# Text layers: the first feed-forward matrix as three fp32r products of split operands

## Chip, cores and metric

The kernel runs on one core of one Trainium2 chip. The metric is the device time of one execution in microseconds; the median of three runs is given, and one further execution was taken with the hardware profiler.

## The reference, cut to what matters

The model has a stage for image tokens, a text encoder of four layers, an attention stage over both, and a mixture of eight experts. The change is in the text encoder: 8 batches of 128 tokens, width D = 256, 16 heads, a feed-forward block with M = 1024 hidden units.

```python
def _block(h, p):
    wq, wk, wv, wc, w1, bb1, w2, bb2, gg1, e1, gg2, e2 = p
    ...
    Q, K, V = (heads(wq), heads(wk), heads(wv))
    scores = jnp.einsum('bhqk,bhlk->bhql', Q, K) / np.sqrt(KD).astype(np.float32)
    attn = jax.nn.softmax(scores, axis=-1)
    out = jnp.einsum('bhql,bhlv->bhqv', attn, V)
    out = out.transpose(0, 2, 1, 3).reshape(B, n, d) @ wc
    h = _layernorm(h + out, gg1, e1)
    ff = jax.nn.relu(h @ w1 + bb1) @ w2 + bb2
    return _layernorm(h + ff, gg2, e2)
```

## The kernel before

The program has four phases, one after the other: `tok_phase` (image tokens), `txt_phase` (text), `mid_phase` (attention and routing) and `expert_phase`. Each engine has its own instruction stream, written out by hand in order, and the streams are tied together by semaphores alone: `wait_ge` stands in the stream and holds everything behind it on that engine.

**Steps.** The text phase has eight steps t, two per layer: a step takes four of the eight batches (j = 0 to 3) through one layer. Even steps are the first of their layer (`w_of(t)` picks one of two sets of weight tiles by layer). The step's TensorE stream (from line 697) interleaves two things: the attention of step t, in eight slots sl = 0 to 7 (two per batch), and the feed-forward block of step u = t - 1, which fills the places where the attention waits for other engines.

**A slot.** VectorE takes the row maxima of the scores (`row_max`, line 906: one reduction and two small instructions), TensorE transposes them (`shift_columns`, line 602), ScalarE copies them out (`shift_out`, line 794), TensorE computes the scores by key with the maxima subtracted (`slot`, line 606, which also holds the next slot's scores and the previous slot's products with the values), and ScalarE takes the exponentials (`exps`). `slot(t, sl)` issues the scores of slot sl + 1, on which `row_max(t, sl + 1)` waits.

**After two slots** a batch's heads are complete: `heads_out` (VectorE, line 915), `out_project` (TensorE, line 646), `residual1` and `norm1` (VectorE, lines 935 and 943), `h1_columns` (TensorE, line 653: two transposes into columns 256 to 511 of PSUM bank BE; `out_project` writes columns 0 to 255 of the same bank) and `h1_out` (ScalarE, line 806), which copies the transposed rows to `h1T`. `out_project(t, j)` waits for `h1_out(t, j - 1)`.

**The feed-forward block.** `up(t, m)` (line 659), for m = 0 to 7, multiplies 128 columns of the first matrix with `h1T` (512 columns: four batches of 128 tokens): two fp32 matmuls of 128x128 by 128x512, accumulated in a PSUM bank. In the trace each fp32 matmul is two records, so a block is four. `relu(t, m)` (ScalarE, line 810) takes it out. `down` multiplies with the second matrix, `residual2` and `norm2` follow on VectorE. In step t the blocks up(u, 0) and up(u, 1) stand before slot 0, up(u, 2) and (u, 3) behind it, (u, 4) before slot 1, (u, 5) and (u, 6) behind it and (u, 7) before slot 2. `up(u, 0)` waits for the four `h1_out` of its step; the last `h1_columns(t, 3)` stands at the very end of the step's stream, behind the first scores of the next step. The blocks of step 7 have no next step and stand alone at the end.

**VectorE's order** in a step (from line 968) puts row_max(t, 6), residual1(t, 1), norm2(u, 1), residual2(u, 3), norm1(t, 1), row_max(t, 7), norm2(u, 2), norm2(u, 3), heads_out(t, 2) and so on, up to row_max(t + 1, 0), k_out(t + 1, 1) and k_plain(t + 1, 1).

**Weights.** SyncE's queue (SP) loads a layer's weights in 12 DMAs (`load_text_layer`, line 164) into one of two sets; the first two layers during `tok_phase`, layers 2 and 3 when the layer two before is through. The attention stage's weights (`load_attn`, line 179, 13 DMAs into the tile `shared`) are issued as the first thing in the text phase.

**The splits that exist already.** The expert phase computes its matrices as three fp32r products of a high and a low part each (L1773, L1788). The high part is a copy to fp32r (ScalarE, L1815), the low part the difference (VectorE, L1870), 128x512 elements at a time.

Of the kernel before, what the change touches and what calls it, by code (L numbers as in the profile page):

```python
# [4 lines left out]
F32 = mybir.dt.float32  # L5
# [9 lines left out]
P = 128  # L15
B, F, L_TOK, HT = 8, 64, 256, 4
D = 256
# [45 lines left out]
def program(nc, a, out):  # L63
    with ExitStack() as ctx:
# [62 lines left out]
        def shared(mem, *shape):  # L127
            return mem.enter_context(nc.sbuf_tensor(*shape))
        cut, at = {}, 0
        for name, dims in (("W", (DC, 4, D)), ("WKA", (DC, D)), ("WQA", (DC, D)), ("BI", (4, D)), ("BKA", (D,)), ("COL", (3, DC))):  # L130
# [6 lines left out]
            if len(dims) == 2:  # L137
# [1 line left out]
            cut[name] = view  # L139
            at += size  # L140
        s["attn_w"] = cut
        s["txt_w"] = [dict(qkv=shared(txt_mem, f"w_qkv{p}", [P, DC, 3, D], F32), wc=shared(txt_mem, f"w_c{p}", [P, DC, D], F32), w1=shared(txt_mem, f"w_1{p}", [P, DC, M], F32),
                           w2=shared(txt_mem, f"w_2{p}", [P, MC, D], F32), vec=shared(txt_mem, f"w_vec{p}", [P, 5, D], F32), b1=shared(txt_mem, f"w_b1{p}", [P, MC], F32)) for p in range(2)]
        for f, made in built:
            if f is mid_phase:
                txt_mem.close()
# [17 lines left out]
def load_text_layer(sp, s, lay, p):  # L164
    a, w, done = s["a"], s["txt_w"][p], s["txt_phase"][f"w_loaded{p}"]

    def at(n):
        return a["L0_txt_" + n]
    for i, n in enumerate(("Wq", "Wk", "Wv")):
        sp.dma_start(w["qkv"][:, :, i, :], at(n)[bass.ds(lay, 1)].rearrange("o (c p) n -> p (o c) n", p=P)).then_inc(done, 16)  # L170
    sp.dma_start(w["wc"][:], at("Wc")[bass.ds(lay, 1)].rearrange("o (c p) n -> p (o c) n", p=P)).then_inc(done, 16)
    sp.dma_start(w["w1"][:], at("W1")[bass.ds(lay, 1)].rearrange("o (c p) n -> p (o c) n", p=P)).then_inc(done, 16)
    sp.dma_start(w["w2"][:], at("W2")[bass.ds(lay, 1)].rearrange("o (c p) n -> p (o c) n", p=P)).then_inc(done, 16)
    for i, n in enumerate(("b2", "g1", "be1", "g2", "be2")):
        sp.dma_start(w["vec"][:, i, :], at(n)[bass.ds(lay, 1), :].to_broadcast([P, D])).then_inc(done, 16)
    sp.dma_start(w["b1"][:], at("b1")[bass.ds(lay, 1), :].rearrange("o (c p) -> p (o c)", p=P), allow_slow_non_contiguous=True).then_inc(done, 16)


def load_attn(sp, s):
# [18 lines left out]
def tok_phase(s, made):  # L198
# [32 lines left out]
    with blk:  # L231
        @blk.sync
        def _(sp):
            def batch_in(t):
                if t >= 2:
                    sp.wait_ge(g["proj_done"], START + 2 * t - 2)
                sp.dma_start(X1[0:F, t % 2, :], x[t]).then_inc(g[f"x_loaded{t % 2}"], 16)

            for i, n in enumerate(("L0_tok_Wq_w", "L0_tok_Wk_w", "L0_tok_Wv_w")):
                sp.dma_start(wraw[:, i, :], a[n]).then_inc(g["tw_load"], 16)  # L240
            for i, n in enumerate(("L0_tok_Wq_b", "L0_tok_Wk_b", "L0_tok_Wv_b")):
                sp.dma_start(WT[F:F + 1, :, i * F:(i + 1) * F], a[n].rearrange("(o h n) -> o h n", o=1, h=1).to_broadcast([1, HT, F])).then_inc(g["tb_load"], 16)
# [8 lines left out]
            for p in range(2):  # L251
                load_text_layer(sp, s, p, p)

        @blk.gpsimd
        def _(pool):
# [178 lines left out]
def txt_phase(s, made):  # L434
    sem = s["sem"]
    if made is None:
        names = ["ids_loaded", "ids_chain", "ids_ready", "sw_emb", "emb_ready", "w_loaded0", "w_loaded1", "aids_ready", "ones_set",
                 "h_tr", "ht_done", "qk_mm", "q_done", "q2_done", "k_done", "k2_done", "v_mm", "v_done", "s_mm", "shift_done", "shift_tr", "shiftT_done", "strips_mm",
                 "st_mm", "exp_done", "pv_mm", "heads_read", "heads_done", "wc_mm", "z1_done", "var1_done", "rstd1_done", "h1_done", "h1b_done",
                 "h1_tr", "h1t_done", "ff1_mm", "ff1_done", "ff2_mm", "z2_done", "var2_done", "rstd2_done", "txt_out",  # L440
                 "txt_chain", "txt_waited"]
# [4 lines left out]
    NS = 8  # L446
    STEPS = 2 * LAYERS
    W = s["txt_w"]
    identB = sb("ident_bf", [P, P], BF16)
# [14 lines left out]
    OT = sb("heads_outT", [P, DC, P])  # L464
    Z = sb("z1", [P, G, D])
    H1B = sb("h1_b2", [P, 2, G, D])
    h1T = sb("h1T", [P, DC, G * P])
    F1T = sb("ff1T", [P, MC, G * P])
    ST = sb("txt_st", [P, 2, G, 6])
    MV = sb("txt_mv", [P, 2, G, 2])  # L470
# [9 lines left out]
    def w_of(t):  # L480
        return W[(t // 2) % 2]

    def weights_in(eng, t):
        if t % 2 == 0:
            lay = t // 2
            eng.wait_ge(g[f"w_loaded{lay % 2}"], START + 192 * (lay // 2) + 192)

    blk = nc.Block()
    with blk:
        @blk.sync  # L490
        def _(sp):
            load_attn(sp, s)
            for lay in range(2, LAYERS):
                sp.wait_ge(g["txt_out"], START + G * (2 * lay - 2))
                load_text_layer(sp, s, lay, lay % 2)

        @blk.gpsimd
        def _(pool):
# [37 lines left out]
        def _(pe):  # L536
# [108 lines left out]

            def out_project(t, j):
                pe.wait_ge(g["heads_done"], START + G * t + j + 1)
                pe.wait_ge(g["h1t_done"], START + G * t + j)
                for c in range(DC):
                    last = nc.tensor.matmul(ps[:, BE, 0:D], OT[:, c, :], w_of(t)["wc"][:, c, :], start=(c == 0), stop=(c == DC - 1))  # L650
                last.then_inc(g["wc_mm"], 1)
# [7 lines left out]
            def up(t, m):  # L659
                if t < 0:  # L660
                    return
                if m < 2:
                    pe.wait_ge(g["q2_done"], START + 2 * (t + 1) + m + 1 if t + 1 < STEPS else START + 2 * STEPS)
                if m == 0:
                    pe.wait_ge(g["h1t_done"], START + G * t + G)
                if m >= 2:
                    pe.wait_ge(g["ff1_done"], START + MC * t + m - 1)
                for c in range(DC):
                    last = nc.tensor.matmul(ps[:, BD[m % 2], :], w_of(t)["w1"][:, c, m * P:(m + 1) * P], h1T[:, c, :], start=(c == 0), stop=(c == DC - 1))  # L669
                last.then_inc(g["ff1_mm"], 1)  # L670

            def down(t, j, part):
# [103 lines left out]
        def _(act):  # L776
# [28 lines left out]

            def h1_out(t, j):
                act.wait_ge(g["h1_tr"], START + G * t + j + 1)
                nc.scalar.activation(h1T[:, :, j * P:(j + 1) * P], ps[:, BE, D:2 * D].rearrange("p (c l) -> p c l", c=DC), ACT.Copy).then_inc(g["h1t_done"], 1)  # L808

            def relu(t, m):  # L810
                if t < 0:
# [12 lines left out]
            for t in range(STEPS):  # L824
# [20 lines left out]

                shift_out(t, 3)
                exps(t, 3)

                shift_out(t, 4)
                exps(t, 4)  # L850

                shift_out(t, 5)
                h1_out(t, 0)
                exps(t, 5)

                shift_out(t, 6)
                exps(t, 6)
                if more:
                    h_out(t + 1, 0)
                    h_out(t + 1, 1)  # L860
# [24 lines left out]
        def _(dve):  # L885
# [29 lines left out]
            def heads_out(t, j):  # L915
# [5 lines left out]
                dve.wait_ge(g["wc_mm"], START + G * t + j)  # L921
                nc.vector.transpose(OT[:].rearrange("p c l -> p (c l)"), T2[:].rearrange("p a k -> p (a k)")).then_inc(g["heads_done"], 1)

            def stats(z, i, j, t, count):
                ch.link(nc.vector.bn_stats(ST[:, i, j, :], z))
                dve.sem_inc(g["txt_waited"], 1)
                ch.link(nc.vector.bn_aggr(MV[:, i, j, :], ST[:, i, j, :]))
                nc.vector.tensor_scalar(out=VE[:, i, j:j + 1], in0=MV[:, i, j, 1:2], scalar1=EPS, scalar2=None, op0=ALU.add).then_inc(g[count], 1)
# [39 lines left out]
            for t in range(STEPS):  # L968
# [22 lines left out]
                residual2(u, 3)
# [955 lines left out]
```

## Time and profile before

| | |
|---|---|
| median of 3 runs | 1462.6 us (1461.27 to 1467.95) |
| profiled execution | 1470.9 us |
| its span (first to last instruction) | 1468.9 us |
| mean granted TensorE clock | 0.917 |
| TensorE busy, matmul / weight load | 1241.9 / 859.3 us |
| VectorE, ScalarE, GpSimd busy | 769.7, 509.2, 246.7 us |

Engines are PE (TensorE matmul), PEld (its weight load), DVE (VectorE), ACT (ScalarE), POOL (GpSimd) and SP (SyncE). "L669" is line 669 of the kernel. A timeline row has the start, the time that the merged instructions take, the engine, the line, the operation, output and inputs, the shape and the count; in brackets the idle time of the engine ahead of it and what ended it. The end of a matmul is modelled and overlaps the next one's start, so the distance between starts is the pace.

### The profile page before, as it was taken

Reading aid. Unit: us, or ns where it says so; the run is one execution under the profiler, and the core shown is the slowest. Engines: PE = TensorE matmul, PEld = TensorE weight load, DVE = VectorE, ACT = ScalarE, POOL = GpSimd, SP = SyncE. Lnnn points to the kernel's source line nnn. Section 1 sums busy time; section 2 is a strip of 40 time slices with the busy share of each in tenths; the row PEclk is TensorE's granted clock in tenths of the full one; section 3 lists DMA queues with packets and bytes.
Section 4 is the critical chain, followed back from the end, with each engine's and each line's share of the span. In section 5 each row is a group of like instructions: output and inputs, shape, how many; then the busy total and the mean of one; then the engine's idle time right before and its main releaser. Section 6 shows DMA issues by size and latency. Waiting matters only on the chain. (4 is left out here: it accounts for less than half of the span.)

```text
span 1468.9 us, 19388 instructions
## 1 busy us (share of the span) xinstructions
PE 1241.9 (85%) x7198; PEld 859.3 (59%) x7198; DVE 769.7 (52%) x1935; ACT 509.2 (35%) x1121; POOL 246.7 (17%) x248
## 2 busy tenths in 40 slices
PE   5885789898989999998859989885189999999991
PEld 3653345555646464645524545453179999999991
DVE  2786364746556574747263554554245645545530
ACT  1111234334343434342114434331053543544520
POOL 2000010101011010101110003212402222323332
PEclk9896789999999999998869999996589999999996
DMA  3163000003000300000042001011224345344324
GB/s 80 29 183 90 4 2 1 1 1 105 1 1 1 105 1 1 1 1 1 1 180 103 19 11 55 33 36 41 82 67 102 68 104 109 67 105 88 74 25 102
DMA packets 57724, 76.39 MB, mean 52 GB/s; under 512 B 11360, under 2 KB 51552, under 8 KB 57056
## 3 DMA queue, kind: packets, MB, share of 16 engines
q1 hardware_dynamic: 44080, 57.94, 13.1%
q0 software_dynamic: 11904, 15.31, 6.2%
q10 hardware_dynamic: 1648, 1.90, 0.4%
q8 instruction: 58, 0.95, 0.3%
q14 instruction: 34, 0.28, 0.1%
HBM read 49.62 MB, written 28.66 MB: 53 GB/s over the span
## 5 line engine op out<-in xcount | busy, mean ns | idle before, releaser
L1748 POOL DMA_INDIRECT mixed_rows<-shared,token_of x64 | 105.0, 1640 | 294.3 <-DMA mixed_rows<-shared,token_of 190.0
L909 DVE TENSOR_REDUCE neg_max<-banks 128x8 f32<-128x1024 f32 x64 | 78.2, 1222 | 138.3 <-PE banks L573 138.3
L1788 PE MATMUL banks<-w_proj_hi,gelu_hi 128*120 128x256 f32 x512 | 144.2, 282 | 1.3 <-DVE shared L1842 1.3
L1788 PE MATMUL banks<-w_proj_hi,gelu_lo 128*120 128x256 f32 x512 | 143.2, 280 | 0.0
L1788 PE MATMUL banks<-w_proj_lo,gelu_hi 128*120 128x256 f32 x512 | 142.8, 279 | 0.0
L1876 DVE TENSOR_TENSOR gelu_lo<-gelu_raw,gelu_hi 128x480 fp32r<-128x480 f32 x128 | 84.3, 659 | 88.5 <-ACT gelu_hi L1825 88.5
L1823 ACT ACTIVATE gelu_raw<-banks 128x480 f32<-128x480 f32 x128 | 71.5, 559 | 167.1 <-issue 159.2
L804 ACT ACTIVATE probsT<-banks 128x512 f32<-128x512 f32 x128 | 69.5, 595 | 162.6 <-PE banks L599 162.6
L669 PE MATMUL banks<-h1T,w 128*128 128x512 f32 x256 | 119.4, 611 | 4.5 <-ACT h1T L808 4.5
L680 PE MATMUL banks<-w,ff1T 128*128 128x256 f32 x512 | 120.2, 384 | 0.0
L680 PEld LDWEIGHTS banks<-w,ff1T 128*128 128x128 f32 x512 | 93.9, 190 | 17.8 <-issue 4.9
L1773 PE MATMUL banks<-x_expertT_hi,w_fc_hi 128*128 128x480 f32 x256 | 98.8, 386 | 5.4 <-issue 5.4
L594 PE MATMUL banks<-qT_masked,kT 32*128 32x256 f32 x512 | 95.9, 452 | 6.1 <-ACT shiftT L797 4.4
L1773 PE MATMUL banks<-x_expertT_hi,w_fc_lo 128*128 128x480 f32 x256 | 99.3, 388 | 0.0
L1221 PE MATMUL banks<-shared,a_gT 128*128 128x512 f32 x192 | 99.2, 641 | 0.0
L1773 PE MATMUL banks<-x_expertT_lo,w_fc_hi 128*128 128x480 f32 x256 | 98.7, 385 | 0.0
L573 PE MATMUL banks<-kT_masked,qT 32*128 32x256 f32 x512 | 95.4, 450 | 0.5
L1788 PEld LDWEIGHTS banks<-w_proj_hi,gelu_hi 128*120 128x120 f32 x512 | 92.9, 181 | 1.5 <-DVE shared L1842 1.5
L1788 PEld LDWEIGHTS banks<-w_proj_hi,gelu_lo 128*120 128x120 f32 x512 | 93.0, 182 | 0.0
L1788 PEld LDWEIGHTS banks<-w_proj_lo,gelu_hi 128*120 128x120 f32 x512 | 92.9, 181 | 0.0
L669 PEld LDWEIGHTS banks<-h1T,w 128*128 128x128 f32 x256 | 45.8, 192 | 59.3 <-issue 59.3
L1825 ACT ACTIVATE gelu_hi<-gelu_raw 128x480 fp32r<-128x480 f32 x128 | 77.5, 606 | 4.1
(238 smaller groups left out, 2251.6 us busy)
## 6 DMA issues: line engine op xcount, KB each, us to landing
w<-in_L_txt_W SPq DMA_DIRECT2D x8, 1024.0 KB, 8.3
w_raw<-in_L_ffn_c_fc SPq DMA_DIRECT2D x8, 1024.0 KB, 6.8
w_raw<-in_L_ffn_c_proj SPq DMA_DIRECT2D x8, 1024.0 KB, 8.4
dispatched<-zero_rows SPq DMA_DIRECT2D x4, 1950.0 KB, 12.6
shared<-dispatched SPq DMA_DIRECT2D x16, 487.5 KB, 4.7
mixed_rows<-hidden SPq DMA_DIRECT2D x24, 128.0 KB, 1.8
tok_x<-in_x SPq DMA_DIRECT2D x8, 256.0 KB, 3.7
out<-mixed_rows SPq DMA_DIRECT2D x2, 768.0 KB, 7.3
```

The costliest lines, as they stand in the source:

```text
L573: return nc.tensor.matmul(ps[:, BA + i % 2, (i // 2) * 256:(i // 2 + 1) * 256], QT[r:r + 32, c, j * P:(j + 1) * P], K2[r:r + 32, c, j, :, ...
L594: nc.tensor.matmul(ps[:, BB + i % 2, (i // 2) * 256:(i // 2 + 1) * 256], KT[r:r + 32, c, j * P:(j + 1) * P], Q2[r:r + 32, c, j, :, :].rear ...
L669: last = nc.tensor.matmul(ps[:, BD[m % 2], :], w_of(t)["w1"][:, c, m * P:(m + 1) * P], h1T[:, c, :], start=(c == 0), stop=(c == DC - 1))
L680: last = nc.tensor.matmul(ps[:, BD[j % 2], 0:D], F1T[:, m, j * P:(j + 1) * P], w_of(t)["w2"][:, m, :], start=(m == 0), stop=(m == MC - 1))
L909: ch.link(nc.vector.tensor_reduce(out=NM[:], in_=ps[:, BA:BA + 2, :].rearrange("p b (i l) -> p (b i) l", i=4), op=ALU.max, axis=AX.X, nega ...
L1221: last = nc.tensor.matmul(ps[:, bank, :], GT[:, j, c, :], W[:, c, 2 * i:2 * i + 2, :].rearrange("p i n -> p (i n)"), start=False, stop=(c ...
L1748: pool.indirect_dma_start(out=s["acc"], out_offset=bass.IndirectOffsetOnAxis(ap=TI[:, n % RING, t:t + 1], axis=0), in_=YO[:, n % 2, t, :], ...
L1773: last = nc.tensor.matmul(ps[:, FCB[m % 4], 0:HALF], FC[e % 2][x][:, c, m * P:(m + 1) * P], XT[y][:, h, c, :], start=((c, x, y) == (0, 0, ...
L1788: last = nc.tensor.matmul(ps[0:CT, 5 + t % 2, 0:D], GH[x][:, h, m, t * CT:(t + 1) * CT], PJ[e % 2][y][:, m, :], start=((m, x, y) == (0, 0, ...
L1823: nc.scalar.activation(G4[:, m % 4, :], ps[:, FCB[m % 4], 0:HALF], ACT.Gelu).then_inc(g["gelu_done"], 1)
L1825: nc.scalar.activation(GH[0][:, h, m, :], G4[:, m % 4, :], ACT.Copy).then_inc(g["g_hi"], 1)
L1876: nc.vector.tensor_tensor(out=GH[1][:, n % 2, m, :], in0=G4[:, m % 4, :], in1=GH[0][:, n % 2, m, :].bitcast(F32), op=ALU.subtract).then_in ...
```

## The change

In the text phase the first feed-forward matrix is computed as three fp32r products: with both operands split in a high part (rounded to fp32r) and a low part (the rest), high x high, high x low and low x high, for each of the two row blocks: six matmuls in a block of `up` where there were two fp32 ones.

- The first matrix is taken out of the layer's two sets of tiles and its load out of `load_text_layer`. It is loaded by itself (`load_text_w1`) into the tile `shared`, and split during the layer's first step into two tiles, in four pieces of 128x512: ScalarE writes the high part (`w1_high`, behind `exps` of slots 3 to 6), VectorE the low part (`w1_low`).
- `h1_out` writes the high part of `h1T`; a new VectorE instruction `h1_low` per batch subtracts it from PSUM and writes the low part. `out_project(t, j)` and `up(t, 0)` now wait for `h1_low`; `up(t, 0)` also waits for the layer's four pieces.
- SP's stream in the text phase: for each further layer the first matrix's load (behind the four pieces of the layer before) and the other weights of the layer after; `load_attn` comes last, behind the last layer's pieces.

```diff
-        s["txt_w"] = [dict(..., w1=shared(txt_mem, f"w_1{p}", [P, DC, M], F32), ...) for p in range(2)]
+        s["txt_w1"] = dict(raw=s["shared"][:, 0:DC * M], parts=[shared(txt_mem, f"w_1_{y}", [P, DC * M], F32R) for y in ("hi", "lo")])
...
-    sp.dma_start(w["w1"][:], at("W1")[bass.ds(lay, 1)].rearrange("o (c p) n -> p (o c) n", p=P)).then_inc(done, 16)
+def load_text_w1(sp, s, lay):
+    sp.dma_start(s["txt_w1"]["raw"].rearrange("p (c n) -> p c n", c=DC), s["a"]["L0_txt_W1"][lay].rearrange("(c p) n -> p c n", p=P)).then_inc(s["txt_phase"]["w1_loaded"], 16)
...
+            for lay in range(1, LAYERS):
+                sp.wait_ge(g["w1_split"], START + 4 * lay)
+                load_text_w1(sp, s, lay)
+                if lay + 1 < LAYERS:
+                    sp.wait_ge(g["txt_out"], START + G * 2 * lay)
+                    load_text_layer(sp, s, lay + 1, (lay + 1) % 2)
+            sp.wait_ge(g["w1_split"], START + 4 * LAYERS)
             load_attn(sp, s)
-            for lay in range(2, LAYERS):
-                sp.wait_ge(g["txt_out"], START + G * (2 * lay - 2))
-                load_text_layer(sp, s, lay, lay % 2)
...
             def out_project(t, j):
                 pe.wait_ge(g["heads_done"], START + G * t + j + 1)
-                pe.wait_ge(g["h1t_done"], START + G * t + j)
+                pe.wait_ge(g["h1l_done"], START + G * t + j)
...
                 if m == 0:
-                    pe.wait_ge(g["h1t_done"], START + G * t + G)
+                    pe.wait_ge(g["h1l_done"], START + G * t + G)
+                    pe.wait_ge(g["w1_split"], START + 4 * (t // 2) + 4)
...
                 for c in range(DC):
-                    last = nc.tensor.matmul(ps[:, BD[m % 2], :], w_of(t)["w1"][:, c, m * P:(m + 1) * P], h1T[:, c, :], start=(c == 0), stop=(c == DC - 1))
+                    for x, y in PAIRS:
+                        last = nc.tensor.matmul(ps[:, BD[m % 2], :], W1P[x][:, c, m * P:(m + 1) * P], h1T[y][:, c, :],
+                                                start=((c, x, y) == (0, 0, 0)), stop=((c, x) == (DC - 1, 1)))
...
+            def w1_high(lay, i):
+                cols = slice(i * FW, (i + 1) * FW)
+                if i == 0:
+                    act.wait_ge(g["w1_loaded"], START + 16 * lay + 16)
+                    act.wait_ge(g["ff1_mm"], START + MC * 2 * lay)
+                nc.scalar.activation(W1[0][:, cols], w1_raw[:, cols], ACT.Copy).then_inc(g["w1_hi"], 1)
...
+            def h1_low(t, j):
+                dve.wait_ge(g["h1t_done"], START + G * t + j + 1)
+                if t > 0 and j == 0:
+                    dve.wait_ge(g["ff1_mm"], START + MC * t)
+                nc.vector.tensor_tensor(out=h1T[1][:, :, j * P:(j + 1) * P], in0=ps[:, BE, D:2 * D].rearrange("p (c l) -> p c l", c=DC),
+                                        in1=h1T[0][:, :, j * P:(j + 1) * P].bitcast(F32), op=ALU.subtract).then_inc(g["h1l_done"], 1)
+
+            def w1_low(lay, i):
+                cols = slice(i * FW, (i + 1) * FW)
+                dve.wait_ge(g["w1_hi"], START + 4 * lay + i + 1)
+                nc.vector.tensor_tensor(out=W1[1][:, cols], in0=w1_raw[:, cols], in1=W1[0][:, cols].bitcast(F32), op=ALU.subtract).then_inc(g["w1_split"], 1)
...
                 norm1(t, 0)
+                first, lay = t % 2 == 0, t // 2
+                if first:
+                    w1_low(lay, 0)
 
                 row_max(t, 5)
+                if first:
+                    w1_low(lay, 1)
                 heads_out(t, 1)
...
                 row_max(t, 6)
+                h1_low(t, 0)
                 residual1(t, 1)
...
                 norm2(u, 3)
+                h1_low(t, 1)
                 heads_out(t, 2)
+                if first:
+                    w1_low(lay, 2)
                 residual1(t, 2)
...
                     k_out(t + 1, 0)
+                h1_low(t, 2)
                 residual1(t, 3)
                 if more:
                     k_plain(t + 1, 0)
+                if first:
+                    w1_low(lay, 3)
                 norm1(t, 3)
                 if more:
                     row_max(t + 1, 0)
+                h1_low(t, 3)
+                if more:
                     k_out(t + 1, 1)
```

## Rows read from the trace of the kernel before

**Rows 1.** The page, part 1: busy time, share of the span, instructions.

```profile
PE 1241.9 (85%) x7198; PEld 859.3 (59%) x7198; DVE 769.7 (52%) x1935; ACT 509.2 (35%) x1121; POOL 246.7 (17%) x248
```

**Rows 2.** Waits of TensorE, 222 to 638 us: us in total, times, longest.

```profile
PE banks L604 <- DVE shift_parts L913: 11.7, 12, 1.6
PE banks L642 <- DVE heads_raw L917: 6.2, 6, 1.0
PE banks L669 <- ACT h1T L808: 4.0, 7, 0.6
PE banks L563 <- ACT v_ones L783: 2.8, 6, 0.5
```

**Rows 3.** Timeline, TensorE: the first block in steps 3, 4, 6 and 7.

```profile
359.58 1.95 PE L669 MATMUL banks<-h1T,w 128*128 128x512 f32 x4 [0.56 <-ACT h1T L808]
...
429.99 1.96 PE L669 MATMUL banks<-h1T,w 128*128 128x512 f32 x4 [0.56 <-ACT h1T L808]
...
567.45 1.96 PE L669 MATMUL banks<-h1T,w 128*128 128x512 f32 x4 [0.57 <-ACT h1T L808]
...
637.80 1.96 PE L669 MATMUL banks<-h1T,w 128*128 128x512 f32 x4 [0.56 <-ACT h1T L808]
```

**Rows 4.** Timeline, TensorE's weight loads: first and last of 26 in a row.

```profile
710.09 0.19 PEld L669 LDWEIGHTS banks<-h1T,w 128*128 128x128 f32 x1 [0.24 <-issue]
...
720.82 0.19 PEld L669 LDWEIGHTS banks<-h1T,w 128*128 128x128 f32 x1 [0.24 <-issue]
```

**Rows 5.** Timeline, expert stage, first and last of 38; line L1773's loads (min/median/max ns).

```profile
1159.66 0.38 PE L1773 MATMUL banks<-x_expertT_lo,w_fc_hi 128*128 128x480 f32 x1
...
1167.74 0.38 PE L1773 MATMUL banks<-x_expertT_hi,w_fc_lo 128*128 128x480 f32 x1
...
L1773 PEld LDWEIGHTS banks<-x_expertT_hi,w_fc_hi x256: 186/188/334, 1069.4 to 1414.7; 128*128 128x128 f32 x128
```

**Rows 6.** Groups by line and shape: busy us, mean ns | idle before, releaser.

```profile
L953 DVE TENSOR_TENSOR h_b<-banks,h_b 128x256 f32<-128x256 f32 x32 | 13.5, 423 | 42.6 <-PE banks L680 42.6
...
L1870 DVE TENSOR_TENSOR w_fc_lo<-w_raw,w_fc_hi 128x512 fp32r<-128x512 f32 x28 | 19.2, 687 | 2.1 <-ACT w_fc_hi L1815 2.1
...
L1815 ACT ACTIVATE w_fc_hi<-w_raw 128x512 fp32r<-128x512 f32 x28 | 17.3, 617 | 2.1 <-DMA w_raw<-in_L_ffn_c_fc 2.1
```

**Rows 7.** Timeline, step 4: out_project(1) on TensorE; end of row_max(6), residual1(1) on VectorE.

```profile
469.38 1.13 PE L650 MATMUL banks<-w_c,heads_outT 128*128 128x256 f32 x4
...
470.89 0.18 DVE L913 TENSOR_TENSOR shift_parts<-neg_max,shift_parts 128x8 bf16<-128x8 f32 x1
470.97 0.42 DVE L939 TENSOR_TENSOR z<-banks,hidden 128x256 f32<-128x256 f32 x1
```

**Rows 8.** Timeline, end of step 3: h1_out(3) on ScalarE, end of the next row_max(0) on VectorE.

```profile
429.46 0.38 ACT L808 ACTIVATE h1T<-banks 128x256 f32<-128x256 f32 x1 [0.40 <-PE banks L656]
...
430.57 0.18 DVE L913 TENSOR_TENSOR shift_parts<-neg_max,shift_parts 128x8 bf16<-128x8 f32 x1
```

**Rows 9.** Timeline, TensorE, slot 7 of step 4.

```profile
478.37 0.23 PE L604 MATMUL banks<-ident_bf,shift_parts 128*128 128x128 bf16 x1 [1.64 <-DVE shift_parts L913]
...
481.48 0.64 PE L642 MATMUL banks<-probsT,v_ones 128*32 128x128 f32 x16 [1.04 <-DVE heads_raw L917]
```

**Rows 10.** Timeline, TensorE: out_project(3) of step 7.

```profile
699.56 2.05 PE L650 MATMUL banks<-w_c,heads_outT 128*128 128x256 f32 x4 [0.57 <-ACT h1T L808]
```

**Rows 11.** Timeline, step 0: out_project(1) on TensorE, end of row_max(6) on VectorE.

```profile
196.04 1.79 PE L650 MATMUL banks<-w_c,heads_outT 128*128 128x256 f32 x4
...
197.40 0.18 DVE L913 TENSOR_TENSOR shift_parts<-neg_max,shift_parts 128x8 bf16<-128x8 f32 x1
```

**Rows 12.** Timeline, TensorE: the eight blocks of step 7.

```profile
706.35 15.49 PE L669 MATMUL banks<-h1T,w 128*128 128x512 f32 x32 [0.56 <-ACT h1T L808]
```

**Rows 13.** Windows: busy us of PE, PEld, DVE, ACT, POOL, granted clock, DMA share, GB/s.

```profile
410.00:415.00 5.00, 3.96 (x32) 2.95 (x31) 2.13 (x5) 1.57 (x4) 0.00 (x0) 0.75 0.00 0
```

**Rows 14.** The page, part 6: DMA issues, KB each, median us to landing.

```profile
w<-in_L_txt_W SPq DMA_DIRECT2D x8, 1024.0 KB, 8.3
```

More of the change, by code:

```diff
@@ L141, in program @@
         s["attn_w"] = cut
-        s["txt_w"] = [dict(qkv=shared(txt_mem, f"w_qkv{p}", [P, DC, 3, D], F32), wc=shared(txt_mem, f"w_c{p}", [P, DC, D], F32), w1=shared(txt_mem, f"w_1{p}", [P, DC, M], F32),
-                           w2=shared(txt_mem, f"w_2{p}", [P, MC, D], F32), vec=shared(txt_mem, f"w_vec{p}", [P, 5, D], F32), b1=shared(txt_mem, f"w_b1{p}", [P, MC], F32)) for p in range(2)]
+        s["txt_w"] = [dict(qkv=shared(txt_mem, f"w_qkv{p}", [P, DC, 3, D], F32), wc=shared(txt_mem, f"w_c{p}", [P, DC, D], F32), w2=shared(txt_mem, f"w_2{p}", [P, MC, D], F32), vec=shared(txt_mem, f"w_vec{p}", [P, 5, D], F32), b1=shared(txt_mem, f"w_b1{p}", [P, MC], F32)) for p in range(2)]
+        s["txt_w1"] = dict(raw=s["shared"][:, 0:DC * M], parts=[shared(txt_mem, f"w_1_{y}", [P, DC * M], F32R) for y in ("hi", "lo")])
         for f, made in built:
@@ L250, in _ @@
                 batch_in(t)
-            for p in range(2):
-                load_text_layer(sp, s, p, p)
+            load_text_layer(sp, s, 0, 0)
+            load_text_w1(sp, s, 0)
+            load_text_layer(sp, s, 1, 1)
         @blk.gpsimd
@@ L446, in txt_phase @@
     NS = 8
+    PAIRS = ((0, 0), (0, 1), (1, 0))
+    FW = DC * M // 4
+    w1_raw = s["txt_w1"]["raw"]
+    W1 = s["txt_w1"]["parts"]
+    W1P = [v[:].rearrange("p (c n) -> p c n", c=DC) for v in W1]
     STEPS = 2 * LAYERS
@@ L466, in txt_phase @@
     H1B = sb("h1_b2", [P, 2, G, D])
-    h1T = sb("h1T", [P, DC, G * P])
+    h1T = [sb(f"h1T_{x}", [P, DC, G * P], F32R) for x in ("hi", "lo")]
     F1T = sb("ff1T", [P, MC, G * P])
@@ L485, in weights_in @@
             lay = t // 2
-            eng.wait_ge(g[f"w_loaded{lay % 2}"], START + 192 * (lay // 2) + 192)
+            eng.wait_ge(g[f"w_loaded{lay % 2}"], START + 176 * (lay // 2) + 176)
     blk = nc.Block()
@@ L807, in h1_out @@
                 act.wait_ge(g["h1_tr"], START + G * t + j + 1)
-                nc.scalar.activation(h1T[:, :, j * P:(j + 1) * P], ps[:, BE, D:2 * D].rearrange("p (c l) -> p c l", c=DC), ACT.Copy).then_inc(g["h1t_done"], 1)
+                nc.scalar.activation(h1T[0][:, :, j * P:(j + 1) * P], ps[:, BE, D:2 * D].rearrange("p (c l) -> p c l", c=DC), ACT.Copy).then_inc(g["h1t_done"], 1)
+            def w1_high(lay, i):
[4 more added lines that the diff above has]
+                nc.scalar.activation(W1[0][:, cols], w1_raw[:, cols], ACT.Copy).then_inc(g["w1_hi"], 1)
             def relu(t, m):
@@ L847, in _ @@
                 exps(t, 3)
+                if t % 2 == 0:
+                    w1_high(t // 2, 0)
                 shift_out(t, 4)
                 exps(t, 4)
+                if t % 2 == 0:
+                    w1_high(t // 2, 1)
                 shift_out(t, 5)
@@ L854, in _ @@
                 exps(t, 5)
+                if t % 2 == 0:
+                    w1_high(t // 2, 2)
                 shift_out(t, 6)
                 exps(t, 6)
+                if t % 2 == 0:
+                    w1_high(t // 2, 3)
                 if more:
```

1 line of the change is left out of this document (added).

## The prediction

> **What bounds the kernel now.** I read the page first: TensorE is busy for 85% of the span [rows 1], and the change lies in the text stage with its eight steps, so the rest of the reading was done there. The view of waits for TensorE over six whole text steps (222 to 638 us) shows four waits worth naming, 24.7 us of 416 [rows 2]: TensorE bounds these steps, and what it waits for is mostly VectorE. The timeline gives the length of a step, from one first block of the first feed-forward matrix to the next: steps 4 and 5 together take 137.46 us, 68.73 each, step 3 takes 70.41 and step 6 takes 70.35 [rows 3]. So a product that gets shorter shortens the step, unless VectorE's work, which the change adds to, is late instead. That is the question: in such a step the gain is about 2.5 us, and any new wait of TensorE is paid in full.
>
> **The gain.** One of the 64 blocks (eight steps, eight blocks of 128 hidden units) is now two fp32 products, four matmul records. In the stretch of blocks alone at the end, 26 weight loads start between 710.09 and 720.82, 0.429 us apart [rows 4], so a block takes 4 x 0.429 = 1.72 us. After the change it is six fp32r products. Their nearest rows are the expert stage's products of the same kind with 480 columns: 38 of them start between 1159.66 and 1167.74, 0.2184 us apart [rows 5]. For 512 columns I scale to 0.233, so a block takes 1.40 us and saves 0.32; 64 blocks save 20.4 us. Bounds: the distance unscaled (0.218; saves 0.41 a block) and the duration that the same rows show, 0.38 us, as the pace (costs 0.71 a block). I take the pace of starts, because the columns of successive products overlap in the row.
>
> The Trainium skill (TensorE: Matmul & The Clock Gate, "Back-to-back issue gap") puts the distance of isolated matmuls at N/2.4 + 2.5 ns, 215.8 ns for 512 columns; by it, as an estimate, a block would take 1.29 us and my sum below would be about 6 us smaller. For 480 columns that rule says 202.5 ns where this trace has 218.4, so the row decides.
>
> **What is added, step by step.** New on VectorE: four `h1_low` per step (the nearest row is a 128x256 addition out of PSUM, 423 ns), and in every even step four `w1_low` (128x512, 687 ns in the expert stage) [rows 6]. A VectorE instruction starts about 0.08 us ahead of its neighbour's end [rows 7], so on a full queue they cost 0.34 and 0.61. New on ScalarE: four `w1_high` per even step, 617 ns [rows 6]; ScalarE waits for TensorE's next slot behind each of them, so I cost them at nothing (if that cover fails, up to 0.6 each). `h1_out` keeps its size.
>
> I follow TensorE's lateness through an odd step, against the step of before.
>
> 1. The seam. Block 0 waited for `h1_out(3)`: ScalarE ends at 429.84, TensorE starts at 429.99 [rows 3, 8]. Now it waits for `h1_low(3)`, which stands in VectorE's queue behind `row_max` of the next step, whose last piece ends at 430.75 [rows 8]. 430.75 + 0.34 + 0.15 for the hand-over gives 431.24: **+1.25**. Behind the waiting block stand the first shift transpose and slot 0, which then are late by as much; `k_out` and `k_plain` come 0.34 later, with room.
> 2. The blocks: 8 x 0.32 = **-2.55**, which leaves -1.3. All eight lie in slots 0 to 2 on a TensorE without idle time, so they count in full.
> 3. `out_project(1)`. It starts at 469.38, right behind slot 5 [rows 7]. Now it waits for `h1_low(0)`, queued behind `row_max(6)`; that ends at 471.07 [rows 7]. Its VectorE chain hangs on TensorE's slots and moves by the same -1.3: 471.07 + 0.34 + 0.15 - 1.3 = 470.26, so the balance is **+0.9**: a new idle of about 2.2 us. `residual1(1)`, `norm2`, the last `residual2`, `norm1` and `row_max(7)` come behind it on VectorE, and TensorE already waits 1.64 us for that last one [rows 9], so nothing is given back.
> 4. `h1_low(1)` stands ahead of `heads_out(2)`, for which TensorE already waits 1.04 us [rows 9]: **+0.34**. `h1_low(2)` falls where VectorE waits for TensorE; I take 0 (bounds 0 and 0.5).
>
> An odd step is thus 1.25 us longer. In an even step `w1_low(0)` and `w1_low(1)` stand on the same VectorE chain ahead of `row_max(6)`: 2 x 0.61 more, 2.45; the other two pieces fall into VectorE's idle time. Steps 1 to 6: 3 x 1.25 + 3 x 2.45 = 11.1. Step 7 has no next step: 0.9 + 0.34, and twice `h1_low` in a bare chain, where `out_project(3)` and the last block 0 now wait 0.57 and 0.56 for `h1_out` [rows 10, 12] and get 0.49 more each: 2.2. Step 0 has no blocks: `out_project(1)` waits from 196.04 until about 198.0, of which some 0.65 comes back because its four matmuls then run at the full clock (1.79 us there, 1.13 in step 4 [rows 7]), and 0.45 for item 4: 1.8 [rows 11]. The last eight blocks stand alone for 15.49 us [rows 12]. Their 32 records at 0.429 are 13.7; the other 1.8 I take for a slow clock at their start and the end of the last one, and keep. 48 products at 0.233 are 11.2, with the 1.8 it is 13.0: -2.5. **Sum of the schedule: 11.1 + 2.2 + 1.8 - 2.5 = +12.6.**
>
> The clock. In step 3 the granted clock averages 0.75 between 410 and 415 us [rows 13], behind slot 7 with its two waits, and this step and step 6 are 1.65 longer than 4 and 5 [rows 3]. I read this as a fall to the lower of the two levels (1.2 GHz) for a moment in two of six steps, behind idle of 1.64 and 1.04. The change adds an idle of 2.2 (odd) to 2.8 (even) behind slot 5, longer than either. Bounds: no more falls, or one in both places of every step and in steps 0 and 7, 12 more. I take 4 more, since the new gap is longer than those that brought the clock down in a third of the steps: 4 x 1.65 = **+6.6**. Together +19.2.
>
> The weights' way. Each layer's first matrix is loaded by itself once the pieces before it are split, a step (69 us) ahead of its use, with 8.3 us to land [rows 14]; SP's queue issues one DMA less in each layer's batch and one more between. The attention weights' 13 issues move from the text stage's start to behind the last split, late in step 6; step 7 and the last blocks cover them. Cost 0; without that cover, about the 8.3 of such a landing.
>
> The profiled execution took 1470.9 us (span 1468.9), 8.3 above the median of 1462.6; the sum is against it, 1490.1, and I put it on the median: **1482**.
>
> **The rivals.**
> - Schedule without more clock falls: +12.6, 1475. For it: steps 4 and 5 had none, with the same waits. Chance 0.13.
> - Falls everywhere, 12 more: +32, 1495. For it: step 7's longer waits are followed by the lower clock. Chance 0.12.
> - No new wait at `out_project(1)`, because VectorE reaches `h1_low(0)` before slot 5 ends: then an odd step is -0.96 and an even one about -0.36, in all about -6, 1457, which is no change. Against it: `row_max(6)` needs a product of slot 5 itself. Chance 0.12.
> - The other side: the added work finds cover everywhere and the blocks give their 20.4 us: 1442. It is decided at block 0 and `out_project(1)`: VectorE's wait for TensorE ahead of `row_max` of the next step, 1.5 us, would have to take `h1_low(3)`, which stands behind it. Chance 0.05.
> - The change does not shorten the products: the weight loads (188 ns) come in line with the columns, 0.188 + 0.233 each, 2.53 us a block, 0.81 more than now instead of 0.32 less: +72, 1547. Against it: the loads in the expert stage last 188 ns while products follow each other every 218 [rows 5]. Chance 0.03. The Trainium skill (the same page, Part 3, "What overlaps and what doesn't") says that a weight load overlaps running matmuls only where the row groups differ; the 218 ns speak against it here.
>
> **How the numbers follow.** My case has 0.55. A measurement of this kernel tells about 0.5%, 7.3 us, from no change. Faster: 0.05. Same: the rival without the new wait, 0.12. Slower: 0.55 + 0.13 + 0.12 + 0.03 = 0.83. The range takes in my case with the bounds of the clock term and a schedule some 9 us cheaper (a faster product, a smaller hand-over): 1466 to 1496, 0.80 of the chance.
>
> **What would show it.** Right: a block's products start 0.22 to 0.24 us apart; `out_project` (L650 now) has a wait of about 2 us on VectorE's low half of h1T once per step, block 0 one of about 1.8; steps 70 (odd) and 71 us (even) where the clock holds. Wrong: steps shorter than 68.7, no idle ahead of `out_project(1)`, or the half clock in no more places than before.

## The result, and the profile after

The changed kernel takes 1504.6 us (median of four runs, 1498.3 to 1506.1) against 1464.7 before (median of four; the three that the prediction had gave 1462.6): a ratio of 1.026, 95% interval 1.024 to 1.029. That is slower, as forecast, but 40 us where 19 were forecast, and outside the range. The profiled execution took 1506.1 us with a span of 1503.9, 35.0 more than the span before.

All of it lies in the text stage, whose end (the last instruction of its last `norm2`) moves from 739.6 to 774.7 us; behind it the two profiled executions take 729.3 and 729.2 us. The page's first line, which answers to [rows 1], shows TensorE busy for hardly longer in a span that is 35 us longer:

```profile
PE 1244.5 (83%) x7326; PEld 894.4 (59%) x7326; DVE 790.3 (53%) x1983; ACT 518.0 (34%) x1137; POOL 249.8 (17%) x248
```

The waits of TensorE over the same six steps, now 226.81 to 671.42 us (us in total, times, longest), answer to [rows 2]:

```profile
PE banks L664 <- DVE h1T_lo L960: 14.3, 6, 2.7
PE banks L618 <- DVE shift_parts L945: 13.5, 12, 1.6
PE banks L685 <- ACT qT_masked L808: 10.5, 6, 1.8
PE banks L656 <- DVE heads_raw L949: 8.2, 6, 1.4
PE banks L577 <- ACT v_ones L800: 2.8, 6, 0.5
```

L664 is `out_project`, L685 the blocks, L618 the shift transposes, L656 the value products. New is the first row, 2.4 us a step. Block 0 waits 1.75 a step instead of 0.56; the row names the masked q, but ahead of step 4 that copy ends at 449.19 and `h1_low(3)` at 449.26, and in the run e4 below, where block 0 starts without `h1_low(3)`, 0.52 is left: it is `h1_low(3)` that it waits for. The step in the timeline of TensorE, from step 3's `out_project(1)` (odd) to step 4's (even) and step 4's slot 7:

```profile
415.01 1.10 PE L664 MATMUL banks<-w_c,heads_outT 128*128 128x256 f32 x4 [2.08 <-DVE h1T_lo L960]
...
449.36 0.47 PE L685 MATMUL banks<-h1T_hi,w_hi 128*128 128x512 f32 x1 [1.75 <-ACT qT_masked L808]
...
491.18 1.77 PE L664 MATMUL banks<-w_c,heads_outT 128*128 128x256 f32 x4 [2.69 <-DVE h1T_lo L960]
...
501.82 0.23 PE L618 MATMUL banks<-ident_bf,shift_parts 128*128 128x128 bf16 x1 [1.64 <-DVE shift_parts L945]
...
505.25 0.64 PE L656 MATMUL banks<-probsT,v_ones 128*32 128x128 f32 x16 [1.37 <-DVE heads_raw L949]
```

The waits in brackets are 2.08 and 2.69 where the prediction had 2.2 and 2.8, 1.75 where it had about 1.8, and the last two of [rows 9] are 1.64 as before and 1.37 instead of 1.04, which is 0.33 more, where the prediction had 0.34 for `h1_low(1)`. The last `row_max(6)` instruction and `h1_low(0)` on VectorE in step 4, which hold `out_project(1)` up:

```profile
490.53 0.18 DVE L945 TENSOR_TENSOR shift_parts<-neg_max,shift_parts 128x8 bf16<-128x8 f32 x1
490.61 0.42 DVE L960 TENSOR_TENSOR h1T_lo<-banks,h1T_hi 128x256 fp32r<-128x256 f32 x1
```

So in these steps the waits came out nearly as worked out, and what is left is the clock. The view of windows, one row for each of steps 1 to 7 (columns as in [rows 13]: length, busy us of PE, PEld, DVE, ACT, POOL, then the granted clock):

```profile
226.81:298.61 71.80, 64.12 (x473) 41.91 (x473) 43.29 (x107) 26.35 (x58) 7.59 (x12) 0.98 0.00 1
298.61:374.40 75.79, 66.91 (x472) 43.72 (x473) 45.57 (x111) 28.53 (x62) 7.97 (x12) 0.93 0.17 51
374.40:449.36 74.96, 67.29 (x472) 43.83 (x473) 43.29 (x107) 26.45 (x58) 7.59 (x12) 0.93 0.00 1
449.36:523.90 74.54, 65.66 (x472) 42.74 (x473) 45.58 (x111) 28.41 (x62) 7.97 (x12) 0.95 0.17 52
523.90:595.69 71.79, 64.11 (x473) 41.88 (x473) 43.29 (x107) 26.34 (x58) 7.59 (x12) 0.98 0.00 1
595.69:671.42 75.73, 66.85 (x473) 43.71 (x473) 45.58 (x111) 28.52 (x62) 7.97 (x12) 0.93 0.05 12
671.42:744.01 72.59, 57.33 (x424) 37.85 (x425) 39.80 (x100) 20.19 (x44) 7.58 (x12) 0.81 0.08 16
```

Before, four of steps 1 to 6 had 1.00 and two 0.98; these are steps 3 and 4 of the kernel before:

```profile
359.58:429.99 70.41, 66.32 (x457) 39.31 (x457) 41.90 (x103) 26.41 (x59) 7.59 (x12) 0.98 0.01 1
429.99:498.72 68.73, 64.65 (x457) 38.11 (x457) 41.88 (x103) 26.30 (x59) 7.58 (x12) 1.00 0.20 56
```

A step at 0.98 was 1.65 us longer than one at 1.00 [rows 3]. Taken window by window of one microsecond, the stretches at the lower of the clock's two levels (0.50 in this view) in steps 1 to 6 sum to 22.2 us of lost full-speed time, against 3.4 before: by the size of those two, 13 falls of the clock against 2, a stretch of twice the length counted as two. One of them stands at `out_project(1)`'s wait in each of the six steps, and in steps 2 and 6 it is twice as long and begins inside the wait; three stand behind slot 7's waits, two behind block 0. Two windows of step 3 show one: the first holds the 2.08 us of idle time, the second follows it.

```profile
412.00:416.00 4.00, 1.92 (x23) 1.33 (x16) 2.58 (x8) 1.08 (x2) 0.55 (x1) 1.00 0.00 0
416.00:420.00 4.00, 4.00 (x13) 3.11 (x12) 2.36 (x7) 0.62 (x2) 0.65 (x1) 0.57 0.00 0
```

TensorE was idle for half of the first; in the second it is busy all the time, at 0.57.

### The profile page after: what moved, and what is told of

The parts are those of the page before. It is cut to its first block and busy times, and to the rows that moved or that the text cites. A ratio compares the mean times of both kernels' runs of the same rounds, so it can differ in the third digit from the quotient of the medians.

```text
span 1503.9 us, 19723 instructions
## 1 busy us (share of the span) xinstructions
PE 1244.5 (83%) x7326; PEld 894.4 (59%) x7326; DVE 790.3 (53%) x1983; ACT 518.0 (34%) x1137; POOL 249.8 (17%) x248
## 5 line engine op out<-in xcount | busy, mean ns | idle before, releaser
L697 PE MATMUL banks<-w,ff1T 128*128 128x256 f32 x512 | 130.6, 408 | 0.0
L697 PEld LDWEIGHTS banks<-w,ff1T 128*128 128x128 f32 x512 | 101.5, 205 | 21.1 <-issue 5.5
L1900 DVE TENSOR_SCALAR shared<-banks,weight_of 120x256 f32<-120x256 f32 x64 | 30.9, 483 | 90.2 <-PE banks L1846 89.9
L530 POOL TENSOR_TENSOR txt_rs<-txt_ve,consts 128x1 f32<-128x1 f32 x32 | 19.3, 602 | 300.4 <-DVE txt_ve L972 300.4
```

Source lines behind the costliest of these rows:

```text
L697: last = nc.tensor.matmul(ps[:, BD[j % 2], 0:D], F1T[:, m, j * P:(j + 1) * P], w_of(t)["w2"][:, m, :], start=(m == 0), stop=(m == MC - 1))
```

## The experiments

Theory A: the time went into the new idle ahead of `out_project(1)` and block 0, and into a fall of the clock behind nearly each of them. Its rivals: the falls come from the new products themselves (B), or VectorE bounds the second half of a step, so that a wait taken away there comes back at the next one (C). Falls are counted in steps 1 to 6 of the profiled execution: 13 in the changed kernel. Each count is of one execution, and the mean granted clock differs from one to the next (0.903 to 0.911 in e7), so a fall or two more or less says little.

**e1, `h1_low(0)` ahead of `row_max(6)`.**

```diff
-                row_max(t, 6)
                 h1_low(t, 0)
+                row_max(t, 6)
```

> Edit: the low half of the first tile of h1T (h1_low(t,0)) is taken ahead of row_max(6) on VectorE, so out_project(1) has nothing new to wait for. Theory A (the new idle ahead of out_project(1), and behind it one fall of the clock per step, 1.7 us of TensorE's work each, is where the time went): the wait of 2.1 to 2.7 us goes in steps 1 to 7 and some 1.5 in step 0, the clock stays up behind slot 5, and TensorE waits again for row_max(7); about 30 us less than the changed kernel, 1471 to 1479. Theory B (the clock falls because of the new products, not because of the wait): the wait goes, the falls stay, some 15 us less, 1486 to 1492. Theory C (VectorE bounds the second half of the step anyway): the wait moves to row_max(7) in full, within 5 us of the changed kernel's 1504.6.

Measured: 1477.7 us (1477.0 to 1481.7), ratio to the kernel before 1.009 (1.006 to 1.012), 26.9 less than the changed kernel. `out_project(1)` still waits 0.55 (odd) and 1.16 (even), the wait for `row_max(7)` is 1.64 as ever, and 5 falls are left. Steps 2 and 4:

```profile
301.89:371.67 69.78, 62.41 (x472) 40.73 (x473) 45.51 (x111) 28.38 (x62) 7.97 (x12) 1.00 0.20 56
...
441.79:511.55 69.76, 62.40 (x472) 40.72 (x473) 45.51 (x111) 28.37 (x62) 7.97 (x12) 1.00 0.21 56
```

One position in VectorE's queue holds two thirds of the loss. B and C as told fall.

**e2, the work of TensorE behind the wait put ahead of it.**

```diff
-                out_project(t, 1)
                 down(u, 3, 0)
+                out_project(t, 1)
```

> Edit: in TensorE's queue down(3,0) (1.9 us) stands ahead of out_project(1); VectorE's order stays. out_project(1) starts no earlier than before, but TensorE works meanwhile. Theory A: idle of 0.3 (odd) to 0.9 us (even) is left, no fall of the clock behind it, 24 to 27 us less than the changed kernel's 1504.6: 1477 to 1481. Theory B (falls come from the products): only the 1.8 us of idle per step are saved, 1490 to 1493. Theory C: residual1(1) and with it row_max(7) come no earlier, TensorE waits there instead, 1498 or more.

Measured: 1491.8 us (1484.9 to 1492.5), ratio 1.017 (1.013 to 1.021). My expectation missed: the wait at `out_project(1)` shrank to 0.76 in step 4, but TensorE then came early to `row_max(7)`:

```profile
485.39 1.10 PE L664 MATMUL banks<-w_c,heads_outT 128*128 128x256 f32 x4 [0.76 <-DVE h1T_lo L960]
493.34 0.23 PE L618 MATMUL banks<-ident_bf,shift_parts 128*128 128x128 bf16 x1 [2.35 <-DVE shift_parts L945]
```

The idle time and the falls (15 of them) moved to the next place where TensorE waits for VectorE: C is right about where idle time goes, and wrong that nothing is won. The time lies where B had it (1490 to 1493), but not for B's reason: B had the falls stay where they were. Moving TensorE's work leaves VectorE's chain as late as it was; e1 moved that chain's head.

**e3, the old products with the new waits.** It leaves the low parts out of the products.

```diff
-                    for x, y in PAIRS:
...
+                    last = nc.tensor.matmul(ps[:, BD[m % 2], :], W1P[0][:, c, m * P:(m + 1) * P].bitcast(F32), h1T[0][:, c, :].bitcast(F32), start=(c == 0), stop=(c == DC - 1))
```

> Edit: each block is again two fp32 products, of the high parts alone; the low parts are still computed, and all new waits stay, but the low parts enter no product. Theory A (waits and what follows them cost the time, the products give theirs back): 64 x 0.32 = 20.4 us more than the changed kernel, 1521 to 1529, the clock falling behind out_project(1) in every step. Theory B (the clock falls because of the fp32r products): few falls, about 1502 to 1508.

Measured: 1514.9 us (1513.2 to 1519.6), ratio 1.035 (1.032 to 1.039), 10 more than the changed kernel where 20 were expected. The falls are 13, as in the changed kernel, so they are not the fp32r products' doing, and B is out. The products' price stands in one stretch without falls, block 0 to `shift_columns(5)` of step 5, here first in e3:

```profile
528.84:564.05 35.21, 34.85 (x246) 19.64 (x246) 16.05 (x38) 13.72 (x28) 2.47 (x4) 1.00 0.01 2
```

and in the changed kernel:

```profile
523.90:556.63 32.73, 32.36 (x262) 22.36 (x262) 16.06 (x38) 13.74 (x28) 2.47 (x4) 1.00 0.01 1
```

2.48 us, all of it TensorE's busy time, against the 2.55 of the prediction. In the profile the text stage from the first block on is 14.5 us longer than with the new products, the rest of the run behind it 6 shorter; what that last difference comes from was not tried.

**e4, the two products that need the low half last in each block.**

```diff
-                    pe.wait_ge(g["h1l_done"], START + G * t + G)
+                    pe.wait_ge(g["h1t_done"], START + G * t + G)
...
-                    for x, y in PAIRS:
...
+                order = [(c, x, 0) for c in range(DC) for x in (0, 1)] + [(c, 0, 1) for c in range(DC)]
+                for n, (c, x, y) in enumerate(order):
+                    if m == 0 and n == 2 * DC:
+                        pe.wait_ge(g["h1l_done"], START + G * t + G)
...
```

> Edit: within a block the two products that read the low half of h1T come last; block 0 starts on h1_out(3) as before the change, and waits for h1_low(3) only ahead of its fifth product. Theory A: of the 1.75 us that block 0 waits, 1.0 to 1.2 go in each of seven seams (the four first products take 0.93 us, a wait of 0.2 to 0.3 is left), and the three falls of the clock that stand at a seam: 7 to 8 us by the wait and up to 5 by the clock, 1491 to 1498. Theory B (falls come from the products): 1496 to 1498, the falls at the seam stay. Theory C (the seam's lateness is absorbed later in the step): 1502 to 1506.

Measured: 1498.9 us (1495.1 to 1499.4), ratio 1.023 (1.019 to 1.026). Block 0's idle time is 0.52, where 1.75 stood:

```profile
447.56 0.47 PE L687 MATMUL banks<-h1T_hi,w_hi 128*128 128x512 f32 x1 [0.52 <-issue]
```

Seven times 1.23 is 8.6. The total fell by only 5.7: the falls at block 0 are gone, but slot 7 now has seven, four more, 15 in all. The waits answer to A, the total to none of the three.

**e5, the idle time filled with work that nobody needs.** The first half of `down(3,0)` is done twice, the first time where TensorE would be idle.

```diff
+                fill(u)
                 out_project(t, 1)
...
+                pe.wait_ge(g["z2_done"], START + G * t + 2)
+                for m in range(4):
+                    nc.tensor.matmul(ps[:, BD[1], 0:D], F1T[:, m, 3 * P:4 * P], w_of(t)["w2"][:, m, :], start=(m == 0), stop=(m == 3))
```

> Edit: behind slot 5 TensorE repeats the first half of down(3,0)'s products (1.9 us, into the bank that down(3,0) then starts anew), ahead of out_project(1); nothing else. out_project(1) waits for h1_low(0) as long as in the changed kernel, 2.1 to 2.7 us after slot 5, but TensorE works meanwhile. Theory A (the idle brings the clock down): the falls behind out_project(1) go, one per step in seven steps at 1.65 us each, up to two more in steps 2 and 6: 11 to 15 us less than 1504.6, 1489 to 1494. Theory D (the wait costs by what it delays on VectorE, the falls come anyway, here or at the next wait): 1500 to 1507.

Measured: 1491.7 us (1490.2 to 1493.4), ratio 1.018 (1.014 to 1.021), 12.9 less than the changed kernel. `out_project(1)` starts as late after slot 5 as in the changed kernel, and nothing of the schedule is won; only the clock differs. Falls: 7, none of them behind `out_project(1)`. Its start in step 4, with the filling work ahead of it:

```profile
483.21 1.99 PE L706 MATMUL banks<-w,ff1T 128*128 128x256 f32 x8
485.97 1.10 PE L664 MATMUL banks<-w_c,heads_outT 128*128 128x256 f32 x4 [0.77 <-DVE h1T_lo L968]
```

It takes 1.10 us, where at this place of the changed kernel it took 1.77. The 4 us behind its start are at the full clock, where the changed kernel had 0.57 (second row):

```profile
485.97:490.00 4.03, 4.03 (x19) 3.50 (x20) 2.36 (x7) 0.63 (x2) 0.65 (x1) 1.00 0.00 0
...
491.18:495.18 4.00, 4.00 (x11) 3.23 (x12) 1.94 (x6) 0.00 (x0) 0.65 (x1) 0.57 0.00 0
```

This run takes away one of the two prices that e1 takes away together. In steps 1 to 6 of e1, as an estimate, eight falls fewer at 1.65 are some 13 us, and six waits at `out_project(1)` shorter by 1.53 are some 9: somewhat more clock than idle time.

**e6, the weights' low parts made by GpSimd.**

```diff
-                nc.vector.tensor_tensor(out=W1[1][:, cols], in0=w1_raw[:, cols], in1=W1[0][:, cols].bitcast(F32), op=ALU.subtract)
+                nc.gpsimd.tensor_tensor(out=W1[1][:, cols], in0=w1_raw[:, cols], in1=W1[0][:, cols].bitcast(F32), op=ALU.subtract)
```

> Edit: the four subtractions per layer that make the low parts of the weights (w1_low) are done by GpSimd instead of VectorE. Theory A (they stand on VectorE's chain ahead of row_max(6) in even steps, 0.6 us each, two of them): out_project(1)'s wait in even steps falls from 2.7 to 2.1 us and the wait for row_max(5) from 0.9 to 0.3; 1.2 us in each of four even steps, and if the longer wait is what brings a second fall of the clock in steps 2 and 6, 3.3 more: 1496 to 1500. Rival (they are hidden): 1502 to 1507.

Measured: 1512.3 us (1509.9 to 1514.7), ratio 1.031 (1.027 to 1.035): 7.7 more instead of 5 to 9 less, with 18 falls. Neither case was right: the wait at `out_project(1)` in even steps stayed at 2.63 us, and the one for `row_max(7)` grew from 1.64 to 2.35. In step 4 VectorE's small bf16 copy in `row_max(6)` lasts 0.72 us, where it lasts 0.18 in the changed kernel, and ends at 493.48, with GpSimd's piece (493.45):

```profile
492.19 1.26 POOL L529 TENSOR_TENSOR w_lo<-shared,w_hi 128x512 fp32r<-128x512 f32 x1
...
492.76 0.72 DVE L958 CAST shift_parts<-neg_max 128x8 bf16<-128x8 f32 x1
```

In `row_max(7)` of the same step it lasts 0.89. The run e7 has the same.

**e7, three changes of order and the GpSimd pieces.** `h1_low(0)` ahead of `norm2(0)` of slot 5, `h1_low(1)` behind `heads_out(2)`, e4's order of products, e6's pieces.

> Edit: h1_low(0) on VectorE ahead of norm2(0) of slot 5, h1_low(1) behind heads_out(2), the products that read the low half last in each block, w1_low on GpSimd. Theory A: no wait at out_project(1), a wait of 0.3 instead of 1.75 at block 0, no added work in the even steps' chain; a step is the 68.73 us of before less 2.5 of the blocks plus 0.3 to 0.9: 66.5 to 67.2, and as many falls of the clock as before: 1447 to 1457, faster than the kernel before (1464). Rival C (VectorE's chain bounds slots 3 to 7, what the blocks gain is waited for there): steps of 68.5 to 69, 1462 to 1468.

Measured: 1469.9 us (1462.2 to 1472.0), ratio 1.002 (0.9995 to 1.0037). Steps without a fall take 66.7 us, as A had it, but 11 falls take the gain back. They stand in the even steps and in one odd one, behind the wait for `row_max(7)`. The end of GpSimd's piece, VectorE's bf16 copy and TensorE's transpose in step 4 (the three rows are from the timelines of these engines):

```profile
476.19 1.26 POOL L529 TENSOR_TENSOR w_lo<-shared,w_hi 128x512 fp32r<-128x512 f32 x1
...
476.60 0.89 DVE L959 CAST shift_parts<-neg_max 128x8 bf16<-128x8 f32 x1
477.52 0.18 DVE L960 TENSOR_TENSOR shift_parts<-neg_max,shift_parts 128x8 bf16<-128x8 f32 x1
...
477.76 0.23 PE L632 MATMUL banks<-ident_bf,shift_parts 128*128 128x128 bf16 x1 [2.64 <-DVE shift_parts L960]
```

A copy of eight numbers a row, 0.18 us elsewhere, lasts 0.89 and ends at 477.49, with GpSimd's piece (477.45). TensorE's wait grows to 2.64, and the clock falls. The Trainium skill (SBUF — State Buffer, "Who interferes with whom") says that VectorE's casts can run in a mode that needs the port pair which it shares with GpSimd, and that the one that comes second stands until the other has finished; these rows agree.

**e8, the pieces back on VectorE, where it waits for TensorE.** The other changes of order are those of e7. The lines marked + are the main ones that were put in.

```diff
+                if first:
+                    w1_low(lay, 0)
                 residual2(u, 1)
...
                 heads_out(t, 2)
+                h1_low(t, 1)
                 if first:
+                    w1_low(lay, 1)
                     w1_low(lay, 2)
```

> Edit: as the run with all of it (e7), but w1_low is back on VectorE, its first piece ahead of residual2(1), where VectorE waits 1.8 us for TensorE in every step, the next two behind heads_out(2), where it waits 1.8 to 2.4, the last where it was. If the long waits for row_max(7) in e7 (2.6 us, and behind them two or three falls of the clock) came from VectorE's small bf16 copy that stood until GpSimd's piece had ended (0.7 to 0.9 us instead of 0.18), they are gone: the wait for row_max(7) is 1.6 to 2.0 us, steps are 66.7 to 67.3 with at most two falls in six, 1452 to 1460. If the falls behind row_max(7) come from TensorE being early (the blocks' gain waited for there), they stay: 1464 to 1470.

Measured: 1456.4 us (1452.2 to 1456.8), ratio 0.993 (0.990 to 0.995): 0.7% faster than the kernel before. The copy is 0.18 us everywhere again, there is no wait at `out_project(1)`, and even steps are as long as odd ones. Steps 2 to 5:

```profile
288.19:354.86 66.67, 62.62 (x472) 40.65 (x473) 45.51 (x111) 28.42 (x63) 7.97 (x12) 1.00 0.17 51
354.86:425.22 70.36, 67.34 (x472) 43.23 (x473) 43.20 (x107) 26.45 (x59) 7.58 (x12) 0.93 0.02 8
425.22:494.44 69.22, 65.41 (x473) 42.22 (x473) 45.52 (x111) 28.52 (x63) 7.96 (x12) 0.95 0.18 49
494.44:561.12 66.68, 62.63 (x472) 40.66 (x473) 43.20 (x107) 26.35 (x59) 7.59 (x12) 1.00 0.02 8
```

66.67 against the 68.73 of before: 2.06 of the blocks' 2.48 are kept. Five falls are left, behind the waits for `row_max(7)` in steps 3 and 4, where I had allowed two: the clock falls there without the slow copy, too.

**e9, `row_max(7)` ahead of `norm1(1)`.** As e8, with `v_rows(0)` of the next step ahead of `h1_columns(1)`, and its copy ahead of `h1_out(1)`.

> Edit: as e8, and row_max(7) stands ahead of norm1(1) on VectorE; so that nothing waits for norm1(1) early, v_rows(0) of the next step goes ahead of h1_columns(1) on TensorE, and its copy ahead of h1_out(1) on ScalarE. Theory A: the wait for row_max(7) shrinks by norm1's 1.2 us to 0.4 to 0.9 us, no clock falls in slot 7, steps of 65.5 to 66.2: 1444 to 1452. Rival: the 1.2 us come back as a wait at h1_columns(1) or at heads_out(2), as long as e8 within 3 us.

Measured: 1473.7 us (1471.7 to 1475.5), ratio 1.005 (1.003 to 1.008). The rival's place was right, but worse than it said: the wait for `row_max(7)` shrank to 1.04, and `heads_out(2)` then came 2.34 late, in each of six steps with one or two falls behind it:

```profile
PE banks L656 <- DVE heads_raw L950: 14.1, 6, 2.3
PE banks L618 <- DVE shift_parts L946: 8.1, 12, 1.0
```

Waits of 1.64 and 1.04 (the steps of e8 without a fall) cost less than one of 1.0 and one of 2.3, behind which the clock falls each time.

## Why the prediction was wrong

- **The gain** was right: the products start 0.233 us apart in the last eight blocks (748.69 to 752.66, 18 starts, as in the rows below), and a step's blocks give 2.48 us, forecast 2.55. The weight loads stay hidden. (The bound "costs 0.71 a block" belongs to 0.38 us scaled to 512 columns; 0.38 as the rows have it costs 0.56. Nothing else rests on it.)

```profile
748.69 0.39 PE L685 MATMUL banks<-h1T_lo,w_hi 128*128 128x512 f32 x1
...
752.66 0.39 PE L685 MATMUL banks<-h1T_hi,w_hi 128*128 128x512 f32 x1
```

- **The schedule** (items 1 to 4) was right in its places and nearly in its sizes: steps 1 to 6 are 28.9 us longer (444.6 against 415.7); with eleven more falls at 1.65 taken off, 10.8, where 11.1 stood. Steps 1 and 5, with one fall each, are 70.15 without it, forecast 69.98; step 4, with two, 71.24, forecast 71.18. The last eight blocks gave 2.5, as forecast. Measured from first block to first block, the seam of a step counts to the one ahead of it; so the sum of 12.6 splits into 1.8 + 1.2 = 3.0 up to step 1's first block, 11.1, 2.2 - 1.2 = 1.0 in step 7, and -2.5. Up to step 1's first block 4.7 were lost instead of 3.0. Step 0 is an even step, and its sum left out `w1_low(0)` and `w1_low(1)`, without giving a reason; at the prediction's own price they are 1.2. And the 0.65 did not come back: `out_project(1)` took 2.05 us there. With both the forecast would have been 4.9. Three rows from step 0 of the changed kernel; the wait in the second was 1.53 before:

```profile
188.34 0.68 DVE L966 TENSOR_TENSOR w_lo<-shared,w_hi 128x512 fp32r<-128x512 f32 x1
...
190.65 0.23 PE L618 MATMUL banks<-ident_bf,shift_parts 128*128 128x128 bf16 x1 [2.61 <-DVE shift_parts L945]
...
197.36 2.05 PE L664 MATMUL banks<-w_c,heads_outT 128*128 128x256 f32 x4 [1.94 <-DVE h1T_lo L960]
```

In step 7 4.0 were lost instead of 1.0, its clock at 0.81 where 0.87 had been. Together 4.7 + 28.9 + 4.0 - 2.5 are the 35 us of the span. That "nothing is given back" behind slot 5 held in the changed kernel and in e1: the wait for `row_max(7)` is 1.64 in all of them.
- **The clock** is the step that failed: the term "I take 4 more" was too small. It was 11 more in steps 1 to 6, 18 us instead of 6.6, and more again in step 7. I took the share of falls behind waits of 1.0 and 1.6 us, two in six steps, and raised it a little for a wait of 2.1 to 2.8. But the share rises steeply. In steps 1 to 6 of all eleven kernels here TensorE has 42 waits of 2.08 to 2.69 us, and at 39 of them the clock fell, inside the wait or behind it and ahead of the next: at all six in the changed kernel, and at all six of 2.3 in e9. The exceptions are step 1 of e3 and step 6 of e2, where it fell only behind the next wait, and step 6 of e6, where it stayed at 1.00 behind a wait of 2.35. Of 48 waits of 1.64 for `row_max(7)`, 11 have a fall of this kind: two of six in e8, none before, where both falls stand behind the 1.04 that follows. This is the rival "falls everywhere, 12 more" with its 32 us, to which I had given 0.12; it describes what happened at `out_project(1)`, and in part elsewhere, though its time of 1495 is still 10 us short.
- **The base.** The sum was made against an execution that was 6.2 us above the median of before (1470.9 against 1464.7), and put on the median unchanged. The other one, of after, stood only 1.5 above its own. In later runs of the kernel before, 1461.1 us goes with a mean granted clock of 0.924 and 1470.8 with 0.916. The execution that I started from has 0.917, so by these figures it had more of the lower clock than its median; where, is not known, as no other execution of this kernel has a trace. That is the remaining 5 of the 40 us.
- **The weights' way** cost nothing that shows: the attention stage's loads are issued from 667.1 to 673.5 us, and what follows the text stage takes as long as before.

Open: why, among steps with the same waits, the clock falls in some and not in others (steps 2 and 3 of e8), and why some falls last two or three times as long.

## What to carry to other kernels

An idle time of an engine whose clock is throttled has two prices, its length and what the clock takes behind it; look at whether the new idle is longer than any that the trace shows, and if so, expect the fall nearly each time rather than a small share of them. When work is added to the engine that the bounding engine waits for, its position in that queue can matter more than its duration: one subtraction per step, moved ahead of its neighbour, was worth 27 us of a run. And count the step's waits together: shortening one may only join it to the next.

## What was not expected of the hardware

Moving a 0.68 us subtraction from VectorE to an idle GpSimd (1.26 us there) made a 0.18 us copy on VectorE last up to 0.89. And 2 us of filling work that changes no result, in time that was idle anyway, made the kernel 12.9 us faster (e5).
